# One 66-column product for both halves of the values, bias rows added by accumulating DMAs, and new orders, in a graph attention layer

## The diff under test

- The hi and lo halves of the values of a head lie side by side in one tile: 32 hi columns, the ones column, a zero column, 32 lo columns. For 7 heads one product of `p_hi` with all 66 columns replaces two of 33; its lower 32 columns land in columns of their own in the bank. The bank has room for 7 such heads, and the eighth keeps separate products.
- VectorE scales the lower columns of the 7 heads in the bank (`scale_lower`) and adds them to the result of the division (`add_lower`); the next mixing waits for the second.
- GpSimd's additions of the bias rows become accumulating DMAs from GpSimd's queue, 32 in all; the residual and the final addition of VectorE now wait for them.
- All subtractions for `n_lo` (but for the first unit's first norm) and `a_lo` are GpSimd's, where VectorE had part of them; 3 of the 8 subtractions for `h_lo` of a unit are VectorE's, where GpSimd had all.
- The products that fold the bias of the feed-forward layer are issued in four parts in the opening.
- The order of the work is different on every engine, in the opening, the loop and the closing; the pieces also use the three `flex` banks in another order.

```diff
     HC = P // HD
-    VW = HD + 2
+    VW = 2 * HD + 2
+
+    WIDE = H - 1
     WS = 16.0
     LN_EPS = 1e-5
     GUARD = 1e-6
@@ -92,7 +94,8 @@
         qT = sb("qT", [P, 2, DC, T], F16)
         kT = sb("kT", [P, 2, DC, T], F16)
         v32 = [sb(f"v32_{m}", [P, 2, D]) for m in range(2)]
-        v = sb("v_hi", [P, U, H, VW], F16), sb("v_lo", [P, U, H, VW], F16)
+
+        v = sb("v", [P, U, H, VW], F16)
 
...
             def add_bias(k, u):
                 h = hid[:, bass.ds(u * U, U), :]
                 row = (bo_row, bf2_row)[k]
-                pool.tensor_tensor(h, h, row[:, :].unsqueeze(1).to_broadcast([P, U, D]), ALU.add)\
-                    .then_inc(bias_added[k], 1)
+                pool.dma_start(h, row[:, :].unsqueeze(1).to_broadcast([P, U, D]), accum_op=ALU.add)\
+                    .then_inc(bias_added[k], 16)
 
             def val_lo_part(u, m):
-                hi, lo = [v[k][:, 2 * m:2 * m + 2, :, 0:HD].rearrange("p b h d -> p (b h) d") for k in range(2)]
+                hi, lo = [v[:, 2 * m:2 * m + 2, :, at:at + HD].rearrange("p b h d -> p (b h) d") for at in (0, HD + 2)]
                 pool.tensor_tensor(lo, v32[m][:, :, :].rearrange("p b (h d) -> p (b h) d", d=HD), hi, ALU.subtract)\
...
             def iteration(i):
+                pool.wait_ge(moments[0], i - 2)
+                inv_std(0, i - 3)
+                pool.wait_ge(norm_hi_ready[0], i * 2 - 9)
+                norm_lo(0, i - 4, 0)
+                pool.wait_ge(h_hi_ready, i * 8 - 55)
+                h_lo_part(i - 7, 0)
+                pool.wait_ge(p_hi_ready, i * 4 - 20)
+                p_lo_part(i - 6, 3)
+                att_lo(i - 6, 0)
+                pool.wait_ge(h_hi_ready, i * 8 - 53)
+                h_lo_part(i - 7, 2)
+                pool.wait_ge(h_hi_ready, i * 8 - 52)
+                h_lo_part(i - 7, 3)
+                pool.wait_ge(h_hi_ready, i * 8 - 51)
+                h_lo_part(i - 7, 4)
+                pool.wait_ge(att_T_hi, i * 2 - 10)
+                pool.wait_ge(aT_ready[1], i * 32 - 176)
+                att_lo(i - 6, 1)
+                pool.wait_ge(h_hi_ready, i * 8 - 49)
+                h_lo_part(i - 7, 6)
+                norm_lo(0, i - 4, 1)
+                add_bias(1, i - 7)
+                pool.wait_ge(bias_added[0], i * 16 - 80)
...
 
             def mix_values(u, j):
                 s = j % 2
-                v_hi, v_lo = v
+
                 for n in range(H):
                     cols, h = chunk(n), head_of(n)
-                    accumulate(mixed[:, h * VW:h * VW + HD + 1],
-                               [(p_hi[s][:, cols], v_hi[:, j, h, 0:HD + 1]), (p_hi[s][:, cols], v_lo[:, j, h, 0:HD + 1]),
-                                (p_lo[s][:, cols], v_hi[:, j, h, 0:HD + 1])])
+                    at, values = h * VW, v[:, j, h, :]
+                    if h < WIDE:
+                        pe.matmul(mixed[:, at:at + VW], p_hi[s][:, cols], values, start=True, stop=False,
+                                  skip_group_check=True)
+                    else:
+                        pe.matmul(mixed[:, at:at + HD + 2], p_hi[s][:, cols], values[:, 0:HD + 2], start=True, stop=False,
+                                  skip_group_check=True)
+                        pe.matmul(mixed[:, at:at + HD], p_hi[s][:, cols], values[:, HD + 2:VW], start=False, stop=False,
+                                  skip_group_check=True)
+                    pe.matmul(mixed[:, at:at + HD + 1], p_lo[s][:, cols], values[:, 0:HD + 1], start=False, stop=True,
+                              skip_group_check=True)
                 e_upper = e32[j][:, :].bitcast(BF16).rearrange("p (k two) -> p k two", two=2)
                 for n in range(H):
                     h = head_of(n)
-                    mm = pe.matmul(mixed[:, h * VW + HD + 1:(h + 1) * VW], e_upper[:, chunk(n), 1], ones_col[:, 0:1],
-                                   start=True, stop=True)
+                    at = h * VW + HD + 1
+                    mm = pe.matmul(mixed[:, at:at + 1], e_upper[:, chunk(n), 1], ones_col[:, 0:1],
+                                   start=False, stop=True, skip_group_check=True)
                 mm.then_inc(mixed_done, 1)
 
             def project(u, pr, dst):
...
             def iteration(i):
-                pe.wait_ge(att_ready, i * 4 - 23)
+                pe.wait_ge(val_sum, i * 2 - 10)
+                pe.wait_ge(nT_ready[0][1], i * 16 - 80)
+                pe.wait_ge(nT_ready[0][0], i * 16 - 80)
+                qk_piece(i - 5, 0, flex[1])
+                pe.wait_ge(out_ready, i * 2 - 14)
+                qk_piece(i - 5, 1, flex[0])
+                qk_piece(i - 5, 2, flex[2])
+                pe.wait_ge(att_summed, i * 4 - 23)
                 pe.wait_ge(p_lo_ready, i * 4 - 22)
                 mix_values(i - 6, 1)
-                qk_piece(i - 5, 2, flex[1])
                 pe.wait_ge(qk_lo, i * 4 - 19)
-                qk_piece(i - 5, 3, flex[0])
-                pe.wait_ge(att_ready, i * 4 - 22)
-                pe.wait_ge(val_lo, i * 2 - 10)
+                qk_piece(i - 5, 3, flex[1])
+                pe.wait_ge(qk_lo, i * 4 - 18)
+                pe.wait_ge(nT_ready[1][1], i * 16 - 112)
+                pe.wait_ge(nT_ready[1][0], i * 16 - 112)
+                ff1_piece(i - 7, 0, flex[0])
+                pe.wait_ge(qk_lo, i * 4 - 17)
+                ff1_piece(i - 7, 1, flex[2])
+                pe.wait_ge(att_summed, i * 4 - 22)
+                pe.wait_ge(p_lo_ready, i * 4 - 21)
...
-            dve.memset(v[0][:, :, :, HD:VW], DEN)
-            dve.memset(v[1][:, :, :, HD:VW], 0.0)
+            dve.memset(v[:, :, :, HD:HD + 1], DEN)
+            dve.memset(v[:, :, :, HD + 1:HD + 2], 0.0)
...
-            per_head = mixed[:, 0:H * VW].rearrange("p (h d) -> p h d", d=VW)
+
+            def per_head(at, n):
+                m = mixed[:, :]
+                return bass.AP(m.tensor, m.offset + at, [[m.ap[0][0], P], [VW, H], [1, n]])
 
             def denominator(u, j):
-                dve.tensor_reduce(denom[:, :], per_head[:, :, HD:VW], AX.X, ALU.max).then_inc(denom_ready, 1)
+                dve.tensor_reduce(denom[:, :], per_head(HD, 2), AX.X, ALU.max).then_inc(denom_ready, 1)
+
+
+            lower = mixed[:, 0:WIDE * VW].rearrange("p (h d) -> p h d", d=VW)[:, :, HD + 2:VW]
+
+            def scale_lower(u, j):
+                dve.tensor_tensor(lower, lower, recip[:, 0:WIDE].unsqueeze(2).to_broadcast([P, WIDE, HD]), ALU.mult)                    .then_inc(lower_scaled, 1)
+
+            def add_lower(u, j):
+                h = att[:, j, 0:WIDE * HD].rearrange("p (h d) -> p h d", d=HD)
+                dve.tensor_tensor(h, lower, h, ALU.add).then_inc(att_summed, 1)
 
             def reciprocal(u, j):
                 dve.reciprocal(recip[:, :], denom[:, :]).then_inc(recip_ready, 1)
 
             def attended(u, j):
-                dve.tensor_tensor(att[:, j, :].rearrange("p (h d) -> p h d", d=HD), per_head[:, :, 0:HD],
+                dve.tensor_tensor(att[:, j, :].rearrange("p (h d) -> p h d", d=HD), per_head(0, HD),
                                   recip[:, :].unsqueeze(2).to_broadcast([P, H, HD]), ALU.mult)\
                     .then_inc(att_ready, 1)
 
...
             def iteration(i):
                 dve.wait_ge(denom_ready, i * 4 - 21)
                 reciprocal(i - 6, 2)
-                norm_lo(0, i - 4, 1)
-                dve.wait_ge(rough_done, i * 2 - 9)
-                maximum(i - 5, 0)
                 dve.wait_ge(recip_ready, i * 4 - 21)
+                scale_lower(i - 6, 2)
                 attended(i - 6, 2)
-                qk_lo_part(i - 5, 3, flex[0])
-                stats(0, i - 2, 1)
+                dve.wait_ge(att_ready, i * 4 - 21)
+                add_lower(i - 6, 2)
+                dve.wait_ge(h_hi_ready, i * 8 - 54)
+                h_lo_part(i - 7, 1)
+                dve.wait_ge(x_loaded, i * 16 - 16)
+                dve.wait_ge(val, i * 2 - 9)
+                val_biased(i - 5, 0, flex[0])
+                stats(0, i - 2, 0)
                 dve.wait_ge(mixed_done, i * 4 - 20)
                 denominator(i - 6, 3)
                 dve.wait_ge(denom_ready, i * 4 - 20)
                 reciprocal(i - 6, 3)
                 dve.wait_ge(recip_ready, i * 4 - 20)
+                scale_lower(i - 6, 3)
                 attended(i - 6, 3)
-                val_biased(i - 5, 0, flex[2])
-                aggregate(0, i - 2)
-                dve.wait_ge(att_T_hi, i * 2 - 10)
-                dve.wait_ge(aT_ready[1], i * 32 - 176)
-                att_lo(i - 6, 1)
+                dve.wait_ge(att_ready, i * 4 - 20)
+                add_lower(i - 6, 3)
```

More of the change, by code:

```diff
@@ L788, in iteration @@
-                pool.wait_ge(h_hi_ready, i * 8 - 40)
-                h_lo_part(i - 6, 7)
-            def closing():
+                pool.wait_ge(norm_hi_ready[1], i * 2 - 13)
+                norm_lo(1, i - 6, 0)
+                pool.wait_ge(norm_hi_ready[1], i * 2 - 12)
```

(215 more changed lines are left out.)

3352 lines of the change are left out of this document (1664 added, 1688 removed).

## The computation

```python
def reference(x, adj, Wq, bq, Wk, bk, Wv, bv, Wo, bo, g1, b1, g2, b2, Wf1, bf1, Wf2, bf2):
    normed = layernorm(x, g1, b1)
    q, k, v = [heads(normed @ W + b) for W, b in ((Wq, bq), (Wk, bk), (Wv, bv))]
    logits = q @ k.T / sqrt(32) + (2 * adj - 1)
    weights = softmax(logits) * (0.25 + 0.75 * adj)
    weights = weights / maximum(weights.sum(-1), 1e-6)
    hidden = x + merge(weights @ v) @ Wo + bo
    h2 = layernorm(hidden, g2, b2)
    return hidden + gelu(h2 @ Wf1 + bf1) @ Wf2 + bf2
```

## Baseline

| | |
|---|---|
| median of 3 runs | 665.84 us (665.72 to 666.69) |
| the profiled execution: its own time, its span | 668.27 us, 666.5 us |
| TensorE (PE) busy | 633.8 us, 95% |
| VectorE (DVE) busy | 498.1 us, 75% |
| ScalarE (ACT) busy | 530.5 us, 80% |
| GpSimd (POOL) busy | 516.8 us, 78% |
| DMA | 49.52 MB, mean 74 GB/s |
| mean granted TensorE clock | 0.986 |

### Profiler output for the unedited kernel

How to read it: one execution, slowest core, us unless ns; L and a number is a source line. 1 busy time by engine, 2 the same in 40 slices (tenths; PEclk the granted TensorE clock), 3 DMA queues, 4 the chain that set the end, 5 groups by cost and what they waited for, 6 DMA issues and landing times.

```text
span 666.5 us, 19894 instructions
## 1 busy us (share of the span) xinstructions
PE 633.8 (95%) x8228; PEld 443.7 (67%) x8228; DVE 498.1 (75%) x878; ACT 530.5 (80%) x841; POOL 516.8 (78%) x424
## 2 busy tenths in 40 slices
PE   5887799999999999999999999899999999999997
PEld 4654467576767758576776858576676767668655
DVE  5888897687888878788878888678787767767310
ACT  5677789788898889889898888888896798778661
POOL 2476689979888797988879797785978966786943
PEclk9987899999999999999999999999999999999999
DMA  8515042233342432323243333336502324311230
GB/s 214 173 50 112 1 81 65 62 84 95 91 64 73 95 77 50 79 75 75 71 94 79 73 68 79 56 73 81 97 18 48 65 48 84 55 41 33 64 95 32
DMA packets 129340, 49.52 MB, mean 74 GB/s; under 512 B 102016, under 2 KB 129024, under 8 KB 129280
## 3 DMA queue, kind: packets, MB, share of 16 engines
q1 hardware_dynamic: 128464, 47.87, 33.6%
q10 hardware_dynamic: 816, 0.79, 0.4%
HBM read 16.13 MB, written 8.39 MB: 37 GB/s over the span
## 4 chain that ended last, share of the span: by engine, by line
PE 49%; POOL 23%; issue 11%; ACT 8%; DMA 4%; DVE 3%; SPq 2%; POOLq 0%; DVEq 0%; ACTq 0%
PE flex L2028 27%; PE flex L2146 12%; POOL h_lo L580 7%; POOL p_lo L568 5%; PE mixed L2028 3%; POOL rstd L549 3%; POOL v_lo L563 2%; POOL minus_mean L546 2%; ACT nrm L1002 2%; PE logit L2106 2%; DMA nT_lo<-n_lo 2%; POOL hid L558 1%; POOL var_eps L547 1%; DMA aT_lo<-a_lo 1%; PE mixed L2016 1%
## 5 line engine op out<-in xcount | busy, mean ns | idle before, releaser
L568 POOL TENSOR_TENSOR p_lo<-p,p_hi 128x1024 f16<-128x1024 f32 x64 | 139.0, 2173 | 68.4 <-ACT p_hi L1037 68.2
L580 POOL TENSOR_TENSOR h_lo<-h,h_hi 128x512 f16<-128x512 f32 x128 | 147.8, 1174 | 39.2 <-ACT h_hi L1047 35.4
L2146 PE MATMUL flex<-wf_hi,h_hi 128*128 128x256 f16 x512 | 139.7, 273 | 1.2 <-ACT h L1043 0.8
L2146 PE MATMUL flex<-wf_hi,h_lo 128*128 128x256 f16 x512 | 139.5, 273 | 0.0
L2146 PE MATMUL flex<-wf_lo,h_hi 128*128 128x256 f16 x512 | 139.5, 273 | 0.0
L1043 ACT ACTIVATE h<-flex,bias_folded 128x512 f32<-128x512 f32 x128 | 87.5, 686 | 38.1 <-PE flex L2028 30.7
L2028 PE MATMUL flex<-nT_hi,wf_hi 128*128 128x512 f16 x256 | 97.2, 380 | 4.0 <-DMA nT_lo<-n_lo 3.6
L2028 PE MATMUL flex<-nT_hi,wf_lo 128*128 128x512 f16 x256 | 97.0, 379 | 0.0
L2028 PE MATMUL flex<-nT_lo,wf_hi 128*128 128x512 f16 x256 | 97.0, 379 | 0.0
L3043 DVE TENSOR_TENSOR p<-e,weight 128x1024 f32<-128x1024 f32 x64 | 84.2, 1331 | 3.7 <-ACT e L1034 3.6
L3038 DVE TENSOR_TENSOR e<-logit,adjT 128x1024 f32<-128x1024 f32 x64 | 76.6, 1214 | 9.8 <-PE logit L2106 9.2
(11 more groups left out here) (123 smaller groups left out, 1619.9 us busy)
## 6 DMA issues: line engine op xcount, KB each, us to landing
hid<-in_x SPq DMA_DIRECT2D x16, 512.0 KB, 4.0
out<-hid SPq DMA_DIRECT2D x32, 256.0 KB, 2.3
adj_sb<-in_adj SPq DMA_DIRECT2D x16, 256.0 KB, 3.0
h_hi<-in_L_gnn_Wf SPq DMA_DIRECT2D x1, 1024.0 KB, 8.9
h_lo<-in_L_gnn_Wf SPq DMA_DIRECT2D x1, 1024.0 KB, 11.2
aT_hi<-a_hi SPq DMA_TRANSPOSE x32, 2.4
aT_lo<-a_lo SPq DMA_TRANSPOSE x32, 2.4
nT_lo<-n_lo SPq DMA_TRANSPOSE x30, 3.1
```

The costliest lines, as they stand in the source:

```text
L568: pool.tensor_tensor(p_lo[s][:, :], p32[s][:, :], p_hi[s][:, :], ALU.subtract).then_inc(p_lo_ready, 1)
L580: pool.tensor_tensor(h_lo[:, f, :], h32[:, f % 4, :], h_hi[:, f, :], ALU.subtract).then_inc(h_lo_pool, 1)
L2146: mm = pe.matmul(dst[:, jj * D:(jj + 1) * D], lhs, rhs, start=(f == 0 and n == 0), stop=(f == FC - 1 and n == 2))
```

## Expected

The prediction took TensorE as the limit: 665.8 - 10.2 = 655.6 us, with 1 us given back for new waits, so 656.5 us, 8 times in 10 between 649 and 667.

## Measured

The edit cost 2.6% of the run time.

The changed kernel takes 683.29 us (median of four, 680.22 to 685.86), against 666.06 us before: a ratio of 1.0256, 95% interval 1.0199 to 1.0313. It is 17 us slower. The four runs lie in two pairs, 680.2 and 680.8, 685.7 and 685.9, and the profiled one is the fastest of them (680.22 us, with a span of 678.4 us), so its trace shows less than the whole loss.

The account below looks back on a forecast made before the run.

Parts of the forecast that it names:

- The products save about 10.2 us on TensorE, and so does the kernel: In the mixings, seven heads need one 28 ns product for two of 25.4: 160 ns a mixing, 10.2 us over 64.
- The longer hold of the one bank is hidden by other products between two mixings: Between mixings, the next one waits some 0.8 us longer for the bank, expected hidden by other products.
- The size of the operations: VectorE's two added operations a mixing, on 224 elements each: about 0.75 us a mixing, 48 us in all.
- VectorE's total: VectorE's busy time over the kernel goes from 498 us to near 535, still under TensorE.
- GpSimd only has to issue the bias DMAs: GpSimd's 32 bias additions become DMAs that it has only to issue; no time was given for this.
- The opening and the end move by a few us either way: The opening and the end, laid out anew, can move by a few us in either direction.
- The strongest way to the other side: Late accumulating DMAs or held GpSimd, 1 us waits in 16 units from VectorE's queue, slower opening: 669 us; slower 0.16.

## Looking back

### Why the prediction was wrong

The prediction was 656.5 us; the kernel took 683.3. The main cause: the traffic of the accumulating DMAs holds up the transposes that TensorE waits for, which costs 20 us in the old orders and about 9 us in the new ones. The new orders lose about 10 us of their own, nearly all of it in the opening. The saving of the products reaches the kernel in the loop and is lost again in the opening and the closing, to VectorE's two new operations.

- **The products save about 10.2 us on TensorE, and so does the kernel.** The first half came out nearly: a mixing went from 0.61 to 0.47 us up to the products of ones, 9.0 us in all. The second half failed. With the products alone in the old orders the kernel took 666.1 us against 665.4. Only in the loop does the saving arrive: five turns, which are 20 mixings, took 190.9 us before and 188.2 with the products alone, 0.14 us a mixing.
- **The longer hold of the one bank is hidden by other products between two mixings.** This held in the loop and failed outside it. With the products but without VectorE's two new operations the kernel took 659.1 us against 665.2; with them 666.1 against 665.4. They take back about 6 us. In five turns of the loop they cost 0.4 us (188.2 for 187.8), so the loss lies in the opening and the closing. Of the 5.7 us between the two recorded executions 3.1 are idle time of TensorE, about what its wait for VectorE ahead of a mixing changes by: it was 0.7 us in all before, 4.1 with the products alone, and 1.2 without the two operations. The other 2.6 us are longer busy time for the same products, at a mean granted clock of 0.987 against 0.989. The size of the operations was foreseen (about 48 us in all, measured 25.3 + 24.5), and VectorE's total too (near 535 us, measured 534.6). That sum said that VectorE stays under TensorE, which tells nothing of the moments at which TensorE waits for it.
- **GpSimd only has to issue the bias DMAs.** This step failed, and weighs most. The term for the traffic was missing. In the old orders the full DMAs took the kernel from 666.1 to 684.4 us; with the same issues but 32 KB for 512 KB each, which leaves most of the bias rows out, it took 664.3. So the traffic costs 20 us there. Of the 21.7 us between these two recorded executions 15.2 are idle time of TensorE, most of it waits for the transposes of the attended values: 11.7 and 3.8 us for the lo and hi halves, against 0.8 and 0.3 with the small DMAs. The other 6.5 us are longer busy time for the same products, at a mean granted clock of 0.975 against 0.984. In each turn of the loop a bias DMA is issued just ahead of a transpose of a_lo (in one turn at 251.7 and 253.7 us), which lands 5.5 us after its issue instead of the usual 2.4. In the new orders the traffic costs about 9 us by the medians, 683.3 against 674.3, and nothing in the loop: there both bias DMAs are issued behind the last transpose of a unit (at 260.3 and 261.1 us, the transpose at 258.2), which lands in 2.4 us. One place that is left is near 181 us: a transpose issued between two bias DMAs frees TensorE 6.5 us after its issue, TensorE waits 3.7 us (1.5 with the small DMAs), and in that window of 10 us its granted clock is 0.83. By the Trainium skill, page "DMA: Bandwidth & Descriptors", section "Queues, rings and completion order", each DMA engine serves the queues that have work for it in turn, one packet at a time. No run here shows the turns themselves; the traces show the delay: from the kernel before to the changed one the median landing of aT_lo stays at 2.4 us, and its longest grows from 4.5 to 6.9. The issue is not free either: the 32 issues show 46.5 us of GpSimd's time (25.0 + 21.5), where the additions took 78.5 in the kernel before.
- **The opening and the end move by a few us either way.** This was mis-sized. With the DMAs small in both, the new orders took 674.3 us and the old ones 664.3, so the new orders cost 10 us by themselves. In the recorded executions the difference lies in the first third: up to the 21st mixing 234.6 us against 223.4, from there to the end 439.5 against 438.6. Part of it is one step of GpSimd's order: the first bias addition, placed ahead of the factors of the next norm, waits 6.7 us for the bias rows to be loaded, and TensorE waits 2.9 us behind it. With that addition moved behind the factors the 21st mixing came 3.3 us earlier, and the kernel took 678.8 us, 4.5 less by the medians, with intervals that just overlap. The rest of the 10 us was not split by a run, nor was the new division of the subtractions between VectorE and GpSimd taken apart from the orders.
- **The strongest way to the other side named the right parts and not the way they act.** The prediction gave it as late accumulating DMAs, or a GpSimd held by them, and waits of about 1 us in each unit from VectorE's longer queue, with 669 us. The late landing of the DMAs themselves costs 0.6 us at most in the old orders; late are the transposes issued behind them. TensorE's waits for these in the loop, 1.2 to 1.5 us a unit, are of the size named, by luck, and single waits of 3.5 us and more come on top.

The recorded executions, cut at the 21st and the 41st mixing (the start of its products of ones), show where each part lies. The middle column is five turns of the loop; the granted clock is 1.00 there in all of them, while the outer columns also carry the noise of one execution each.

| us | up to the 21st mixing | five turns of the loop | from the 41st mixing on |
|---|---|---|---|
| the kernel before | 223.7 | 190.9 | 251.9 |
| the products alone | 223.3 | 188.2 | 251.9 |
| the products alone, without VectorE's two operations | 220.2 | 187.8 | 249.7 |
| the products and the bias DMAs, old orders | 232.3 | 195.3 | 256.1 |
| the same with DMAs of 32 KB | 223.4 | 188.1 | 250.4 |
| the changed kernel | 236.3 | 188.9 | 253.2 |
| the changed kernel with DMAs of 32 KB | 234.6 | 188.9 | 250.6 |

The parts add up by counting: 666.1 with the products alone, plus 18 for the DMAs in the old orders gives 684.4, and the new orders bring that to 683.3. By the medians the new orders avoid more than half of the DMAs' traffic cost (9 for 20 us) and lose as much elsewhere (10 us).

### What to carry to other kernels

A DMA that relieves an engine is not free because its engines are idle most of the time: price it by what else is on its way when it is issued, above all the small transfers that the critical engine waits for, and issue it behind them: so placed, the same DMAs cost nothing in the loop here. Where one buffer passes back and forth between two engines, work added to the hold can be hidden in the loop and on the path in the opening and the closing: look at each stage, whatever the busy shares are. A wait for data that an engine needs late must not stand in its order ahead of something that another engine needs early.

### What was unexpected of the hardware

How long an operation of VectorE takes depended on GpSimd's load by where its inputs lie. When GpSimd did the bias additions in the new orders, the subtraction for h_lo, with two inputs in SBUF, went from 992 to 1404 ns, and the product p from 1338 to 1642, while the sum with one input in PSUM stayed (1216 and 1214 ns). VectorE's busy time went from 534.6 to 571.7 us for the same work. Within that one run, the h_lo subtractions with GpSimd's own operations in less than a tenth of their time took 687 ns on average (7 of 48), those with GpSimd at work in over nine tenths 1579 ns (27); for the sum with the PSUM input it was 1214 and 1213 ns. By the Trainium skill, page "SBUF — State Buffer", section "Who interferes with whom", a VectorE instruction with two SBUF inputs contends with a GpSimd instruction that reads SBUF; the trace agrees. So taking additions from GpSimd also made VectorE faster: in the old orders it was busy 541.9 us with the additions and 529.1 with the small DMAs. The kernel gained little by it: with the DMAs small it was still only 0.24% faster than before (0.9976, 0.9952 to 1.0000).
